# Two layer norms transposed in f32 instead of as f16 halves, with the row halves and GpSimd's splits moved to other stages

**Profiler page.** One profiled execution on the slowest core, in us unless ns is written; L12 is line 12 of the kernel. 1 busy time (PEld: TensorE's weight loads), 2 busy tenths in 40 slices (PEclk: granted clock), 3 DMA queues, 4 the chain that ended last, 5 costly groups with the idle time before them and its releaser, 6 DMA issues.

```text
span 423.1 us, 13743 instructions
## 1 busy us (share of the span) xinstructions
PE 301.0 (71%) x5349; PEld 202.8 (48%) x5349; DVE 283.7 (67%) x590; ACT 218.6 (52%) x426; POOL 169.6 (40%) x128
## 2 busy tenths in 40 slices
PE   0369979989647699762857804165999999999950
PEld 0356657455434122212757703133777777777740
DVE  2873955599985535759240397952888888887853
ACT  3646627667434577535552436000767676676740
POOL 5200082267210456499200040005366666666540
PEclk9999989999955599995559976555999999999985
DMA  4105649340034799400002502001011111111004
GB/s 148 46 4 121 139 149 193 114 152 5 5 115 159 273 398 412 159 2 0 2 2 66 220 0 99 0 0 32 25 35 36 39 33 37 33 39 32 32 14 152
DMA packets 31178, 37.20 MB, mean 88 GB/s; under 512 B 20964, under 2 KB 23524, under 8 KB 29716
## 3 DMA queue, kind: packets, MB, share of 16 engines
q1 hardware_dynamic: 28628, 32.55, 23.6%
q0 software_dynamic: 2496, 3.84, 3.0%
HBM read 29.33 MB, written 7.14 MB: 86 GB/s over the span
## 4 chain that ended last, share of the span: by engine, by line
PE 35%; DVE 12%; issue 4%; ACT 2%; DMA 2%; POOL 1%; SPq 1%; DVEq 0%; POOLq 0%; ACTq 0%
PE ps L836 16%; PE ps L848 5%; PE ps L747 2%; PE ps L804 2%; PE ps L760 2%; DVE arena L1167 1%; PE ps L849 1%; DVE arena L1186 1%; PE ps L821 1%; ACT arena L1004 1%; PE ps L438 1%; PE ps L731 1%; PE ps L780 1%; PE ps L722 1%; DVE arena L1449 1%
## 5 line engine op out<-in xcount | busy, mean ns | idle before, releaser
L836 PE MATMUL ps<-arena 128*128 128x128 f16 x936 | 74.6, 226 | 5.1 <-DVE arena L1505 2.8
L1043 ACT ACTIVATE arena<-ps 128x384 f32<-128x384 f32 x78 | 38.2, 490 | 66.4 <-PE ps L836 66.4
L836 PEld LDWEIGHTS ps<-arena 128*128 x936 | 54.5, 99 | 19.5 <-issue 12.4
L1132 POOL DMA_INDIRECT arena<-rows_x,arena x39 | 38.0, 973 | 52.8 <-DVE arena L1464 40.6
L1505 DVE TENSOR_TENSOR arena<-ps,arena 128x384 f32<-128x384 f32 x78 | 43.5, 558 | 20.1 <-ACT arena L1043 15.8
L1144 POOL DMA_INDIRECT parts<-arena x39 | 38.4, 984 | 35.2 <-DVE arena L1492 32.8
L1091 POOL TENSOR_TENSOR arena<-arena 128x1024 f32<-128x1024 f32 x8 | 23.1, 2910 | 55.9 <-DMA arena<-c_dram 55.9
L1488 DVE TENSOR_TENSOR arena<-arena 128x384 f16<-128x384 f32 x78 | 42.8, 549 | 0.1
L1112 POOL TENSOR_TENSOR arena<-arena 64x768 f16<-64x768 f32 x16 | 26.3, 1641 | 39.6 <-ACT arena L972 39.6
L848 PE MATMUL ps<-arena 128*128 x234 | 38.2, 228 | 2.0 <-DVE arena L1492 1.6
L1028 ACT CAST arena<-arena 128x384 f16<-128x384 f32 x78 | 39.2, 503 | 0.0
(11 more groups left out here) (207 smaller groups left out, 623.9 us busy)
## 6 DMA issues: line engine op xcount, KB each, us to landing
arena<-in_wc SPq DMA_DIRECT2D x8, 1024.0 KB, 8.0
arena<-in_w SPq DMA_DIRECT2D x16, 384.0 KB, 5.6
c_dram<-arena SPq DMA_DIRECT2D x32, 128.0 KB, 2.8
arena<-c_dram SPq DMA_DIRECT2D x16, 256.0 KB, 4.6
arena<-in_w SPq DMA_DIRECT2D x1, 1536.0 KB, 8.6
arena<-in_numbers SPq DMA_DIRECT2D x1, 1024.0 KB, 9.6
rows_x<-arena SPq DMA_DIRECT2D x1, 1024.0 KB, 3.9
arena<-parts SPq DMA_DIRECT2D x8, 128.0 KB, 2.5
```

Of the source, the lines that this page charges most:

```text
L836: mm = pe.matmul(bank(2 * w + half)[:, c * P:(c + 1) * P], wt.rearrange("p a n -> p (a n)"), xb[b % 2][:, i * P:(i + 1) * P], start=(i == ...
L1043: act.activation(s32[half], bank(half)[:, 0:HALF], ACT.Silu).then_inc(s_rdy, 1)
L1132: pool.indirect_dma_start(xg[b % 4], None, rows_x, bass.IndirectOffsetOnAxis(ap=row_i[:, b:b + 1], axis=0)).then_inc(gathered[b % 4], 16)
```

**Starting point.**

| what | us |
|---|---|
| median of three runs | 426.8 |
| lowest and highest | 424.53, 426.81 |
| the profiled execution's span | 423.1 |
| TensorE busy, VectorE busy, ScalarE busy, GpSimd busy | 301.0, 283.7, 218.6, 169.6 |
| norm 2 with its columns, from the second FFN sum's end to the first Fourier matmul | 189.97 to 202.95 |
| norm 3 with its columns, from its first reduction to the first logit matmul | 244.70 to 259.95 |
| the map's 32 matmuls (line 804), start and duration | 279.02, 9.05 |
| store of the gathered rows, issue to landing | 3.9 |
| load of W2 (1536 KB), issue to landing | 8.6 |
| one of GpSimd's four PRI products (line 1118) | 3.07 |
| two column copies of ScalarE for the Legendre weights (line 995), together | 2.19 |

**Computes.**

```python
x = x + L0_conv(ln(x))                 # windowed attention-like scores, 8 heads
t = t + L0_ffn(ln(t))                  # 8 experts, all dense, gated by the top two
x = x + L1_conv(ln(x))                 # norm 2 in the code
t = t + L1_ffn(ln(t))                  # norm 3 in the code

def L1_conv(x, weights, pct, w):       # spherical convolution
    xf = rfft(x, axis=-1) * (2 * pi / nlon)
    x_spec = einsum('lmt,bctm->bclm', pct * w, xf)
    out_block = einsum('bilm,iolm->bolm', x_spec, wc)
    xf_out = einsum('lmt,bclm->bctm', pct, out_block)
    return irfft(xf_out, n=nlon, axis=-1) * nlon

def L1_ffn(x, router_w, w1, w2, w3):
    probs = softmax(flat @ router_w.T)
    topk_probs, topk_idx = top_k(probs, 2)
    gates = onehot(topk_idx) * topk_probs / (topk_probs.sum() + 1e-9)
    h = silu(flat @ w1[e]) * (flat @ w3[e])
    out = sum_e gates[:, e] * (h @ w2[e])
```

**Patch.** Norms 2 and 3 no longer make f16 halves. Each group is transposed in f32 as soon as it is scaled (two transposes of two tiles each), into a bank of its own, and ScalarE alone copies it to `XT`. The Fourier product and the second router's logits use `XT` in f32 with 64 rows each, alternating between the upper and the lower 64 partitions; the DFT table is put together in f32 by two matmuls in the first FFN. Tokens' rows still are gathered as f16 halves: ScalarE makes the high part right after reading its share of the logits, before the exponential, and VectorE makes the rest after the map's inputs, while TensorE multiplies the map; only then are they stored. ScalarE's Legendre weights are made after the second square of norm 2. GpSimd makes two of the four PRI products during the first FFN and the two others after norm 2 is scaled. W2 is loaded one step earlier, and its split is made in two halves, ScalarE's part inside the convolution.

```diff
-            def norm_transposes_f32():
+            def norm_transposes_f32(L):
                 for g in range(NG):
-                    pe.wait_ge(ln_xn, NG + g + 1)
+                    pe.wait_ge(ln_xn, NG * L + g + 1)
                     for j in range(2):
                         src = xc[:, 4 * g + 2 * j:4 * g + 2 * j + 2, :].rearrange("p j c -> p (j c)")
-                        mm = pe.transpose(bank(g // 2)[:, (g % 2) * 256 + j * P:(g % 2) * 256 + (j + 1) * P], src, identF[:])
-                    if g % 2:
-                        mm.then_inc(ln_tp, NG // 2)
+                        mm = pe.transpose(bank(g)[:, j * P:(j + 1) * P], src, identF[:])
+                    mm.then_inc(ln_tp, 1)
+
+            def logits(n):
+                pe.wait_ge(xs_hi, NG * (2 if n == 0 else 4))
+                for j in range(NT):
+                    r = j % 2
+                    rows = slice(64 * r, 64 * r + 64)
+                    mm = pe.matmul(lbank(n, r)[:, 8 * (j // 2):8 * (j // 2) + 8], XT[rows, (j // 2) * P:(j // 2 + 1) * P],
+                                   small[rows, 8 * n:8 * n + 8], start=True, stop=True)
...
             def convolution():
 
+                pe.wait_ge(dft_rdy, 1)
                 pe.wait_ge(xs_hi, 3 * NG)
-                pe.wait_ge(xs_lo, 3 * NG)
-                for k in range(4):
-                    for i8 in range(8):
-                        i = 8 * k + i8
-                        col = (i % 16) * P + (i // 16) * 64
-                        for n, xs in enumerate((XH, XL)):
-                            mm = pe.matmul(bank(4 + k)[0:64, i8 * 64:(i8 + 1) * 64], xs[:, col:col + 64], FW[:],
-                                           start=(n == 0), stop=(n == 1))
+                for half in range(2):
+                    for jj in range(8):
+                        for r in range(2):
+                            rows = slice(64 * r, 64 * r + 64)
+                            col = jj * P + 64 * half
+                            mm = pe.matmul(bank(4 + 2 * half + r)[0:64, jj * 64:(jj + 1) * 64], XT[rows, col:col + 64],
+                                           FW[rows, :], start=True, stop=True)
                     mm.then_inc(a_rdy, 1)
...
 @block.scalar, norm
                 for g in range(NG):
+                    if L == 2 and g == 2:
+                        legendre()
...
+                if L:
+                    for g in range(NG):
+                        act.wait_ge(ln_tp, NG * L + g + 1)
+                        act.copy(*transposed(L, g)).then_inc(xs_hi, 1)
                     return
...
 @block.scalar, convolution and ffn1
+                act.wait_ge(ld_w2, 16)
+                for n in range(2):
+                    act.copy(W2hi[:, 24 * n:24 * n + 24, :], w2v[:, 24 * n:24 * n + 24, :]).then_inc(w2_hi, 1)
                 act.wait_ge(t_rdy, 1)
                 act.copy(YT[:, 0:4, :, :].rearrange("p g r n -> p (g r n)"), bank(2)).then_inc(yt_rdy, 1)
 
             def ffn1():
-                act.wait_ge(ld_w2, 16)
-                act.copy(W2hi, w2v).then_inc(w2_hi, 1)
                 norm(3, 7)
+                act.wait_ge(lg_rdy, 2)
+                act.copy(tile_logits(1), lbank(1, 1)[:, 0:64].rearrange("p (a e) -> p a e", e=8)).then_inc(lg_read, 1)
+                row_hi(3)
                 gates()
...
 @block.gpsimd
+                if n in (6, 11):
+                    pool.wait_ge(st_done, n + 1)
+                    parity(n // 8, 0)
+                    pool.wait_ge(pri_rdy, n // 8 + 1)
             pool.wait_ge(st_done, 16)
             pool.memset(SXF, 0.0).then_inc(sx_zero, 1)
-            pool.wait_ge(ld_pc, 32)
+            pool.wait_ge(ln_xn, 3 * NG)
             for n in range(2):
-                for b in range(2):
-                    ins = pool.tensor_scalar(PRI[n][:, :, b, :], pctr, pmask[:, 2 * n + b:2 * n + b + 1], None, ALU.mult)
-            ins.then_inc(pri_rdy, 1)
-
-            pool.wait_ge(w2_hi, 1)
-            pool.tensor_tensor(W2lo, w2v, W2hi, ALU.subtract).then_inc(w2_rdy, 1)
+                parity(n, 1)
+
+            for n in range(2):
+                part = slice(24 * n, 24 * n + 24)
+                pool.wait_ge(w2_hi, n + 1)
+                pool.tensor_tensor(W2lo[:, part, :], w2v[:, part, :], W2hi[:, part, :], ALU.subtract).then_inc(w2_rdy, 1)
...
 @block.vector, ffn1
                 ins = dve.tensor_tensor(OR, numbers, pos_h.unsqueeze(1).broadcast_to([P, P, 32]), ALU.is_equal)
                 ins.then_inc(map_in, 1)
+                row_lo(3)
```

More of the change, by code:

```diff
@@ L189, in build @@
         scratch = sb("scratch", [P, 1])
-        GH = sb("gateH", [P, 16], F16)
-        GW = sb("gateW", [P, 16], F16)
-        FW = sb("dftw", [P, 64], F16)
+        FW16, FW = sb("dftw16", [P, 64], F16), sb("dftw", [P, 64])
+        fold = sb("fold", [P, 64], F16)
+        fold_rdy, dft_in, dft_rdy = sem("fold_ready"), sem("dft_in"), sem("dft_ready")
         m1, m2, sm = [sb(n, [P, NT]) for n in ("m1", "m2", "sm")]
@@ L223, in build @@
         XD = {1: 2, 2: 2 + 2, 3: 2 + 2 + 2}
-        HL = {0: 0, 2: NG, 3: 2 * NG}
+        HL = {0: 0, 3: NG}
         ld_f0, ld_wc, ld_gi, ld_pc, ld_st, ld_w2 = (sem("ld_f0"), [sem(f"ld_wc{n}") for n in range(8)], sem("ld_gi"),
                                                     sem("ld_pct"), [sem(f"ld_stage{n}") for n in range(4)], sem("ld_w2"))
-        b2_hi, f0_rdy, gh_hi = [sem(s) for s in ("ffn0_bias_hi", "ffn0_bias_ready", "gates_hi")]
+        b2_hi, f0_rdy = [sem(s) for s in ("ffn0_bias_hi", "ffn0_bias_ready")]
         lanes, lane_rdy, sel_rdy = sem("lanes_summed"), sem("lanes_ready"), sem("selectors_ready")
@@ L231, in build @@
             "gates_split_hi", "gates_split", "gates_transposed", "gates_spread", "gate_rows_ready", "gated", "y_kept", "y_turned")]
-        gw_rdy, st_hi, st_done, wb_rdy = sem("gate_weights_ready"), sem("stage_hi"), sem("stage_done"), sem("wb_ready")
+        st_hi, st_done, wb_rdy = sem("stage_hi"), sem("stage_done"), sem("wb_ready")
         lg_rdy, lg_read, ex_in, ex_rdy = sem("logits_ready"), sem("logits_read"), sem("exp_in"), sem("exp_ready")
@@ L249, in build, with spectrum, transposed @@
             "tp_ready", "xb_ready")]
-        def spectrum(k):
-            return XF[0:64].rearrange("p m r i -> p (m r) i")[:, :, 8 * k:8 * k + 8].rearrange("p n i -> p i n")
+        def spectrum(half, r):
+            i0 = 16 * half + r
+            return XF[0:64].rearrange("p m r i -> p (m r) i")[:, :, i0:i0 + 15:2].rearrange("p n i -> p i n")
+        def transposed(L, g):
+            dst, src = XT[:, 256 * g:256 * g + 256], bank(g)[:, 0:256]
+            if L != 2:
+                return dst, src
+            return (dst.rearrange("p (j o b t) -> p j o b t", j=2, o=2, b=2),
+                    src.rearrange("p (j b o t) -> p j o b t", j=2, b=2, o=2))
         def mixing(n):
@@ L265, in modes, with lbank, tile_logits @@
             return Y[0:64].rearrange("p r o m -> p (r o) m")[:, :, 8 * mb:8 * mb + 8].rearrange("p n m -> p m n")
+        def lbank(n, r):
+            return bank((7 if n == 0 else 7) - r)
+        def tile_logits(r):
+            return lg.rearrange("p (a r) e -> p a r e", r=2)[:, :, r, :]
         def bcol(kind, hg):
@@ L282, in columns_win @@
             return copy(bass.AP(dst.tensor, dst.offset + half * 1024 + u0 * 8, [list(dst.ap[0]), [8, 4], [64, 16], [1, 8]]), src)
[L284 to L289, removed]
-            for b in range(2):
-                ins = copy(dst.rearrange("p (j o b t) -> p j o b t", j=4, o=2, b=2)[:, :, :, b, :],
-                           src.rearrange("p (j b o t) -> p j b o t", j=4, b=2, o=2)[:, :, b, :, :])
-            return ins
         def XW(xs, k):
@@ L338, in _ @@
                              (wff.rearrange("p g c -> p (g c)"), "wfin"),
-                             (ones2[:], "ones"), (small[:], "small"), (identf[:], "identf"), (FW[:], "dft")):
+                             (ones2[:], "ones"), (small[:], "small"), (identf[:], "identf"), (FW16[:], "dft")):
                 sp.dma_start(dst, inp[src]).then_inc(ld_small, 16)
@@ L396, in _ @@
                     load_weights(n - 4)
+            sp.wait_ge(c_rdy, 3)
+            sp.dma_start(w2f, inp["w2"]).then_inc(ld_w2, 16)
             sp.wait_ge(c_rdy, 4)
-            sp.dma_start(w2f, inp["w2"]).then_inc(ld_w2, 16)
             sp.dma_start(RT, inp["routing"]).then_inc(ld_rt, 16)
@@ L405, in _ @@
             sp.dma_start(out[0:P, :], inp["zeros"][0:P, 0:C]).then_inc(st_init, 16)
-            sp.wait_ge(ln_lo, 3 * NG)
+            sp.wait_ge(ln_lo, HL[3] + NG)
             sp.dma_start(rows_x[P:, :].rearrange("(p j) n -> p j n", p=P),
@@ L425, in _, with norm_transposes @@
         def _(pe):
-            def norm_transposes(L):
-                if L == 0:
-                    pe.wait_ge(ld_small, LD_SMALL)
+            def norm_transposes():
+                pe.wait_ge(ld_small, LD_SMALL)
                 for g in range(NG):
[L431 to L434, removed]
```

(85 more changed lines are left out.)

2 lines of the change are left out of this document (1 added, 1 removed).

**Estimate beforehand.** Norms 2 and 3 were taken to lie wholly on the chain of waits, TensorE idle meanwhile; 5.1 + 1.4 + 2.9 + 4.3 - 0.7 = 13.0 us, from 426.8 to 413.8 us, between 409.5 and 419.5.

**Effect.** Change in run time: -2.7%.

The changed kernel takes 414.12 us (median of four runs, 412.73 to 416.47) against 426.74 us (four runs, 424.53 to 426.81): ratio 0.9725, 95% interval 0.9678 to 0.9772. It is faster, by 12.6 us between the medians and by 9.7 to 13.7 us by the interval. The ratio is estimated from the runs together and is not the quotient of the two medians, which would be 0.970; it stands for 11.7 us. Measured once more the kernel gave 417.66 us (413.64 to 420.55) against 426.29 us, ratio 0.9765 (0.9683 to 0.9848).

A forecast was written before the change was run, and what follows sets the result against it.

The forecast's parts named there:

- The tails of the norms: Last scaling to first matmul: norm 2's 6.4 us and norm 3's 5.6 shrink to 1.3, saving 5.1 and 4.3 us.
- GpSimd out of the norms: Norm 2's two operations of 1.12 and 1.13 us become 0.42, saving 1.4; norm 3's centring, 3.38 to 0.42, saves 2.9.
- What is moved stays hidden: VectorE's 2.5 us of rows fit beside the map's 9.05; store about 3 us before gather; high parts 0.3 us to spare.
- the 0.5 us allowed for them: Allowance for W2, which should land before ScalarE's copies; these end just when YT is wanted.
- The f32 product costs nothing: The f32 Fourier product has as many passes as the f16 pair, so its 3.6 us were kept.
- 0.5 after each norm: TensorE's granted clock after each norm, which the prediction left as it was.
- PRI products in the first FFN are free: Two PRI products fit GpSimd's idle time in the first FFN; slower case: 3.07 us products hold up staging and VectorE.
- the saving terms: The sum's savings in norms 2 and 3: 5.1, 1.4, 2.9 and 4.3 us, before 0.7 us was taken off.

**Why the prediction was right in its total, and which steps missed.**

The forecast was 413.8 us, between 409.5 and 419.5; 414.12 was measured, against 426.74 before, and 416.16 against 426.29 us in a repetition. The cause of the gain is that the stretch between the last scaling of norms 2 and 3 (counted from 0) and the first matmul that uses it no longer holds the f16 halves, their transposes through two pairs of banks and the copies by two engines: it fell from 6.40 to 1.30 us and from 5.56 to 1.21 us. The second cause is that GpSimd's operations (the PRI products and the subtraction that gives W2's rest) no longer run beside these norms, 1.41 and 2.97 us. In the six stages that the change touches the trace shows 10.66 us less; the interval of 9.7 to 13.7 us holds that, and the rest of the 12.6 us cannot be assigned to the change, since unchanged stages wander by up to 3.2 us between executions.

- **The tails of the norms: right.** Forecast were 5.1 and 4.3 us, with 1.3 us left after the last scaling; measured 5.10 and 4.35 us. With the PRI products and W2's load and split put back to their old places they are as short (1.30 and 1.21), and with only these GpSimd moves made in the kernel before nearly as long as before (6.40 and 5.44), so the gain comes with the f32 transposes. Of norm 2's 5.10 us, 0.84 are the time that VectorE's f16 halves lost beside the PRI products (3.33 us there, 2.49 in norm 3 with GpSimd idle); it goes because no VectorE work is left in that stretch. In norm 3 the halves end 2.41 us after the last scaling and transposes and copies take the other 3.15. No run parts the missing halves from the bank for each group and the copies by one engine, so how much each is worth is not shown.
- **GpSimd out of the norms: right.** Forecast were 1.4 and 2.9 us, measured 1.41 and 2.97. In the kernel before, the centring of norm 3 took 3.38 us and ended at 248.53, GpSimd's subtraction at 248.26; with the subtraction put back it again took 3.38 us, and 0.42 without it. With only the GpSimd moves made the kernel took 420.49 against 426.2 us. The Trainium skill, "SBUF — State Buffer", section "SBUF: two separate sides", says that VectorE and GpSimd share one pair of ports as an exclusive lock: a VectorE operation with two inputs in SBUF, started behind a GpSimd operation that reads SBUF, is blocked until that one ends. The trace agrees for the subtraction, as the stalled centring ended 0.27 us after it. For the PRI products of some 3 us it differs, and the measurement decides: a centring from 191.24 to 192.36 and a scaling from 194.33 to 195.46 lost 0.70 and 0.71 us and did not wait for a product's end, and the scaling between them, beside the same products, took 0.43 us.
- **What is moved stays hidden: right.** The halves' 2.50 us lie beside the map's 9.02 us, the store lands 3.6 us before the gather, and W2's copies ended just as ScalarE turned to its next copy, that of YT: that stage took 15.29 against 15.26 us, so that the 0.5 us allowed for them were not needed. The high parts, made ahead of the exponential, held nobody up: from the first copy of the logits to the map's first matmul it is 17.95 us, against 18.01 before. The move of the halves is not what pays: with the halves made right behind the norm the stretch from the logits to the map took 21.64 us, as with them beside the map (21.66).
- **The f32 product costs nothing: right for the Fourier product, missed for the logits.** The sum priced the Fourier passes (3.53 us after, 3.62 before) but had no term for the router's logits: 32 f32 passes of 3.59 us for 32 f16 matmuls of 0.96, 2.59 us more up to the map. The row that prices them was in the profile before: the first router already ran the same f32 logits, in 3.59 us (at 128.45). Two things make the 2.63 us. In the f16 form 32 transposes ran between norm 3 and the logits; the granted clock was at 0.50 over the first 16 and at 1.00 when the logits started. In the f32 form eight transposes ran and it was still at 0.50. (The same 32 transposes behind norm 2 left it at 0.50, so they alone do not decide it.) With unread matmuls filling TensorE during the norm it stayed at 1.00 and the logits took 1.96 us: 1.63 us are the clock, 1.00 us the form. The prediction left the granted clock as it was, "0.5 after each norm"; for the logits that assumption failed, together with the missing term. The Trainium skill, "TensorE: Matmul & The Clock Gate", section "Weight-path perf modes — Fast Weight Load (FWL) and DoubleRow", says that the fast weight load is on for 128 weights when the type is not FP32. The passes' spacing at equal clock, 61 ns in f32 (1.96 us for 32) and 30 ns in f16 (0.96 for 32), agrees with that, though no run tried f16 weights in the same place with everything else equal.
- **Norm 1: missed, small.** The sum had no term for it, and the stage from the load behind attention to the first gated product took 0.58 us more in all six executions with the f32 part and none in the one without. The copies of norm 1's columns, now in four pieces by ScalarE alone, are not the cost: the first router's logits start 6.37 us after that load instead of 6.85. But ScalarE loads a function table (1.28 us) ahead of its exponential. Before, it did so at 127.11, ahead of the logits; now it does so at 134.01, behind the copy of the DFT table and so behind the logits, and the exponential and Gelu start 0.21 us later after the load (11.72 and 13.34 instead of 11.51 and 13.13). The other 0.37 us stand between the transposes of the gates and VectorE's first use of them (0.87 us from start to start instead of 0.50); why is open.

```profile
127.11 1.28 ACT L977 ACT_TABLE_LOAD   x1
...
134.01 1.28 ACT L972 ACT_TABLE_LOAD   x1
```

- **PRI products in the first FFN are free: right as far as these runs go.** The changed kernel's first profile showed that stage 1.3 us longer, but its second 0.4 us shorter than before; with all four products put behind norm 2 it was 46.03 us, against 46.06 in that second profile.

So the saving terms, 13.7 us, measured 13.83, but the costs were 3.17 us where the sum allowed 0.7, and for other things: 0.5 for W2's copies, and 0.2 whose source it does not name. The stages give 10.7 us for a forecast of 13.0; that the time came out within 0.4 us of the forecast is partly the luck of executions, and the repetition's 416.16 us shows how much that can be.

**What to carry to other kernels.**

Where an engine's work stands in a chain with nothing beside it, price the stretch from the last operation of one stage to the first of the next, and see what of it can run group by group in step with the work ahead: here that turned 6.40 into 1.30 us. Price every product whose operand type changes, not only the largest one, and look first for a row of the same form elsewhere in the kernel. Shortening a stage can also change the clock at which TensorE comes to the next one; read the granted clock at the next matmuls, and if they are on the path, unread matmuls in the gap can pay (here the kernel took 411.88 us with them, 0.966 of the kernel before, against 0.9765 without them in the same measurement; 1.9 us of it can be assigned to them).

**What the runs showed of the hardware.**

- Both clock levels, 0.50 (1.2 GHz) and 1.00 (2.4 GHz), were seen for the same code in the Fourier stage. In the first profile of the changed kernel the Legendre product's 64 passes took 2.15 us at a granted clock of 0.93 (205.00 to 207.30), with all PRI products behind norm 2 3.68 us at 0.50:

```profile
205.00:207.30 2.30, 2.15 (x64) 1.97 (x64) 0.05 (x2) 0.05 (x2) 0.00 (x0) 0.93 0.03 7
```

```profile
202.00:206.10 4.10, 3.68 (x64) 3.49 (x64) 0.31 (x2) 0.32 (x2) 4.10 (x2) 0.50 0.02 4
```

  The stage is some 12.1 or some 13.8 us long by that, in the f16 form (12.06 with the GpSimd moves alone, 13.62 before) as in the f32 form, and in two executions of the same code it went both ways (12.15 and 13.89). The inverse Legendre product did the same once: 9.23 us at 0.82 in place of 7.68 at 1.00. A saving below 2 us cannot be read there from one profile each.
- A GpSimd operation of about 3 us with one f32 tensor input beside VectorE's norm 2 cost a VectorE operation 0.70 us, while one of 6.02 us with two inputs held one in norm 3 for the rest of its time. Why they differ was not tried.
